# The order of the LayerNorm steps, weight pieces and first score steps in the QKV stage of an attention kernel on eight cores

**Profile.** One profiled execution on the slowest core, in us unless ns is written; L12 is line 12 of the kernel. 1 busy time (PEld: TensorE's weight loads), 2 busy tenths in 40 slices (PEclk: granted clock), 3 DMA queues, 4 the chain that ended last, 5 costly groups with the idle time before them and its releaser, 6 DMA issues.

```text
span 3309.0 us, 66956 instructions; the slowest of 8 cores (3288.4 to 3309.0 us)
## 1 busy us (share of the span) xinstructions
PE 3220.4 (97%) x25736; PEld 1440.6 (44%) x25736; DVE 2203.9 (67%) x2397; ACT 1623.0 (49%) x1744; POOL 174.2 (5%) x141
## 2 busy tenths in 40 slices
PE   7899999989989999999999999999999999999999
PEld 2344444434434444444444444444444444444444
DVE  6445556554667887878888878787787536535463
ACT  3222223222367777777777777777777403112230
POOL 1222222211100000000000000000000000000000
PEclk8999999999999999999999999999999999999999
DMA  7376476666851021210212102121110543683342
GB/s 220 106 210 174 136 219 186 169 168 182 220 159 40 3 66 40 54 53 3 65 40 54 53 16 58 35 54 53 23 58 28 183 125 102 180 249 115 102 137 96
DMA packets 222117, 350.11 MB, mean 106 GB/s; under 512 B 27864, under 2 KB 140504, under 8 KB 215920
## 3 DMA queue, kind: packets, MB, share of 16 engines
q1 hardware_dynamic: 217072, 329.03, 35.6%
q0 software_dynamic: 4736, 16.80, 1.9%
HBM read 234.98 MB, written 110.78 MB: 104 GB/s over the span
## 4 chain that ended last, share of the span: by engine, by line
PE 84%; DVE 5%; DMA 5%; issue 2%; SPq 2%; ACT 1%; DVEq 0%; ACTq 0%
PE ps_s L508 21%; PE ps_a L529 10%; PE ps_c L561 7%; PE ps_s L612 5%; PE ps_s L616 5%; PE ps_s L614 5%; PE ps_a L551 5%; PE ps_x L529 5%; PE ps_x L551 2%; PE ps_s L481 2%; PE ps_s L483 2%; PE ps_s L482 2%; DMA ST_s<-st 1%; SPq L1525 1%; PE ps_a L616 1%
## 5 line engine op out<-in xcount | busy, mean ns | idle before, releaser
L1208 DVE SCALAR_TENSOR_TENSOR plo<-p 128x1024 bf16<-128x1024 f32 x1024 | 1190.8, 1217 | 332.3 <-ACT p L788 331.1
L788 ACT ACTIVATE p<-ps_s,nsh 128x1024 f32<-128x1024 f32 x1024 | 1133.5, 1115 | 429.5 <-PE ps_s L508 417.7
L529 PE MATMUL ps_a<-p,vh 64*128 64x512 bf16 x2752 | 631.3, 385 | 8.7 <-DMA vh<-V_s 6.9
L529 PE MATMUL ps_x<-p,vh 64*128 64x512 bf16 x1344 | 411.1, 385 | 1.0 <-issue 1.0
L508 PE MATMUL ps_s<-qh,kh 64*128 64x512 bf16 x2048 | 400.1, 377 | 4.6 <-ACT p L788 3.5
L508 PE MATMUL ps_s<-qh,kl 64*128 64x512 bf16 x2048 | 401.5, 376 | 0.0
L508 PE MATMUL ps_s<-ql,kh 64*128 64x512 bf16 x2048 | 400.4, 375 | 0.0
L612 PE MATMUL ps_s<-op,wr 128*128 128x512 bf16 x800 | 303.2, 379 | 3.8 <-DVE qb L1275 2.9
L616 PE MATMUL ps_s<-op,wr 128*128 128x512 bf16 x800 | 303.2, 379 | 0.0
L614 PE MATMUL ps_s<-op,wr 128*128 128x512 bf16 x800 | 303.2, 379 | 0.0
L529 PEld LDWEIGHTS ps_a<-p,vh 64*128 64x128 bf16 x2752 | 196.8, 94 | 167.5 <-issue 29.9
(11 more groups left out here) (249 smaller groups left out, 4294.3 us busy)
## 6 DMA issues: line engine op xcount, KB each, us to landing
wr<-WS_s SPq DMA_DIRECT2D x280, 256.0 KB, 2.7
WS_s<-wos SPq DMA_DIRECT2D x20, 1024.0 KB, 7.1
xn<-xN SPq DMA_DIRECT2D x32, 512.0 KB, 9.2
xt<-xT SPq DMA_DIRECT2D x16, 1024.0 KB, 17.7
V_s<-vt SPq DMA_DIRECT2D x16, 1024.0 KB, 4.6
vh<-V_s SPq DMA_DIRECT2D x16, 1024.0 KB, 11.5
WS_s<-woa SPq DMA_DIRECT2D x20, 768.0 KB, 4.6
op<-XO_s SPq DMA_DIRECT2D x14, 1024.0 KB, 8.0
```

The source lines that it names most:

```text
L529: op = tensor.matmul(dst, vh[h % 2][rows, kp + 16 * j], pup[i % PRING][rows, j * 512:(j + 1) * 512, 1], start=(kp == 0 and j == 0), stop=( ...
L788: scalar.activation(out=p32[i % PRING][:], in_=ps_s[i % 2][:], func=AF.Exp, scale=0.125, bias=nsh[:, h // 2:h // 2 + 1]).then_inc(s_p32, 1)
L1208: vector.scalar_tensor_tensor(out=plo[i % PRING][:], in0=p32[i % PRING][:], scalar=PSCALE, in1=pup[i % PRING][:, :, 1], op0=ALU.mult, op1= ...
```

**Old kernel.**

- time, median of 3 runs: 3316.47 us (3311.94 to 3709.29)
- time of the profiled execution: 3310.66 us
- its span, slowest core (core 0): 3309.0 us (cores 3288.4 to 3309.0 us)
- TensorE (PE) busy: 3220.4 us, 97% of the span
- VectorE (DVE) busy: 2203.9 us, 67%
- ScalarE (ACT) busy: 1623.0 us, 49%
- core 0, 180 to 240 us: PE busy: 60.00 us, 284 matmuls, DMA share 0.84
- core 0, 720 to 780 us: PE busy: 50.94 us, 228 matmuls, granted clock 0.91
- core 0, 780 to 840 us: PE busy: 48.98 us, 223 matmuls, granted clock 0.94
- core 0, 920 to 940 us: PE busy: 9.99 us, granted clock 0.74

**Computes.**

```python
xn = _layernorm(x, axis=-1)                       # x: 4 x 4096 x 1024, float32
# attention
qkv = jnp.einsum('bnc,dc->bnd', xn, qkv_w) + qkv_b
qkv = qkv.reshape(B, N, 3, HEADS, HEAD_DIM).transpose(2, 0, 3, 1, 4)
q, k, v = (qkv[0], qkv[1], qkv[2])
attn = softmax(jnp.einsum('bhqd,bhkd->bhqk', q, k) * HEAD_DIM ** (-0.5), axis=-1)
out = jnp.einsum('bhqk,bhkd->bhqd', attn, v)
att = jnp.einsum('bnc,dc->bnd', out.transpose(0, 2, 1, 3).reshape(B, N, C), proj_w) + proj_b
# experts
_, idx = jax.lax.top_k(xn[:, 0, :] @ Wr + br, 2)
h = gelu(jnp.einsum('bsd,bkde->bkse', xn, W1[idx]) + b1[idx])
ffn = sum over k of (jnp.einsum('bkse,bkef->bksf', h, W2[idx]) + b2[idx]) / 2
x = x + att + ffn
```

**Modification.** The last two V tiles (158 and 159) get a score step in front of each: `scores(0)`, tile 158, `scores(1)`, tile 159, on TensorE, and their two exponentials in front of the evacuations of those tiles on ScalarE. The loads of the second head's K, Q and V move behind the last stores of the stage. Rows `xn` of quarters 0 and 1 of a chunk are loaded in the chunk before the one in which they are used (at r == 8), quarters 2 and 3 at r == 1 and not 3. From the second chunk on, each step of the LayerNorm of the next chunk is one tile sooner on VectorE, ScalarE and SyncE. From tile 10 on, the weight pieces are split five tiles ahead and not four. The tiles at which nine gathers, units and sums stand are moved by one.

```diff
-GUARD_AFTER = FIRST[NCH - 1] + 13
+GUARD_AFTER = FIRST[NCH - 1] + 11
...
-    return n + 4 if n < 20 else None
+    return [n + 4] if n < 10 else [14, 15] if n == 10 else [n + 5] if n < 19 else []
...
-UNIT_AT = [35, 43, 52, 60, 66, 83, 91, 95, 99, 105, 109, 115, 121, 125, 131, 137, 141, 144, 147, 150]
-SUMS_AT = [39, 46, 55, 63, 69, 87, 94, 98, 102, 109, 112, 118, 125, 128, 134, 141, 144, 147, 150, 152]
+UNIT_AT = [35, 43, 51, 60, 66, 83, 91, 96, 100, 104, 108, 115, 120, 124, 131, 136, 140, 144, 147, 150]
+SUMS_AT = [39, 46, 54, 63, 69, 87, 94, 98, 102, 108, 111, 118, 124, 127, 134, 140, 143, 147, 150, 152]
...
-GATHER_AT = [33, 41, 48, 57, 65, 82, 89, 90, 96, 100, 104, 111, 114, 120, 127, 130, 136, 142, 145, 148]
+GATHER_AT = [33, 41, 48, 56, 65, 82, 89, 91, 96, 100, 104, 110, 113, 120, 126, 129, 136, 142, 145, 149]
...
# TensorE
+            for n in range(NT):
+                if n >= NT - 2:
+                    scores(n - NT + 2)
+                tile(n)
             for i in range(NS + LB):
-                if i < NS:
+                if 2 <= i < NS:
                     scores(i)
...
# ScalarE
+                if n >= NT - 2:
+                    exps(n - NT + 2)
                 evac_hi(n)
...
-                    if r == 5:
+                    if r == (5 if c == 0 else 4):
                         ln_std(c + 1)
-                    if r == (15 if c in SHIFTED else 10):
+                    if r == (15 if c in SHIFTED else 10 if c == 0 else 9):
                         ln_hi(c + 1, 0)
                         ln_hi(c + 1, 1)
...
# VectorE
+                    early = 0 if c == 0 else 1
-                    if r == 1:
+                    if r == 1 - early:
                         ln_stats(c + 1, 0)
                         ln_stats(c + 1, 1)
...
-                    if r == 4:
+                    if r == 4 - early:
                         ln_mean(c + 1)
-                    if r == 6:
+                    if r == 6 - early:
                         ln_rstd(c + 1)
-                    far = 5 if c in SHIFTED else 0
+                    far = 5 if c in SHIFTED else -early
...
# SyncE
+                if c == 0 and r == 0:
+                    ld_xn(1, 0)
+                    ld_xn(1, 1)
+                    ld_xt(1)
                 if c + 1 < NCH:
-                    if r == 0:
-                        ld_xn(c + 1, 0)
-                        ld_xn(c + 1, 1)
-                        if c not in SHIFTED:
-                            ld_xt(c + 1)
-                    if r == 3:
+                    if r == (3 if c == 0 else 1):
                         ld_xn(c + 1, 2)
                         ld_xn(c + 1, 3)
-                    if r == 7:
+                    if r == 1 and c > 0 and c not in SHIFTED:
+                        ld_xt(c + 1)
+                    if r == (7 if c == 0 else 6):
                         stats_row(c + 1)
+                    if r == 8 and c + 2 < NCH:
+                        ld_xn(c + 2, 0)
+                        ld_xn(c + 2, 1)
...
                     ld_qk(0)
-                    ld_qk(1)
                 if c == NCH - 1 and r == 11:
                     sync.wait_ge(s_vst[0], 16 * NCH)
                     ld_v(0)
-                    ld_v(1)
...
+            ld_qk(1)
+            ld_v(1)
             for P in (2, 7, 4, 3):
```

More of the change, by code:

```diff
@@ L459, in _, with tile @@
                               start=True, stop=True).then_inc(s_b0, 1)
-            for n in range(NT):
+            def tile(n):
                 c, kind, i = TILES[n]
@@ L728, in evac_hi, with exps @@
                 op.then_inc(s_hi, 1)
+            def exps(i):
+                h = head_of(i)
+                if i == 0:
+                    scalar.wait_ge(s_nsh, 1)
+                    scalar.wait_ge(s_esa, 16 * NU)
+                    for j in range(2):
+                        scalar.wait_ge(s_ess[j], 16 * OTHER.count(j == 1))
+                scalar.wait_ge(s_S, i + 1)
+                if i >= PRING:
+                    scalar.wait_ge(s_BC, (i - PRING) // G + 1)
+                scalar.activation(out=p32[i % PRING][:], in_=ps_s[i % 2][:], func=AF.Exp,
+                                  scale=0.125, bias=nsh[:, h // 2:h // 2 + 1]).then_inc(s_p32, 1)
             scalar.wait_ge(s_pool, 1)
@@ L749, in _ @@
                 r = n - FIRST[c]
+                if n >= NT - 2:
+                    exps(n - NT + 2)
                 evac_hi(n)
-                if piece_at(n) is not None:
-                    w_hi(piece_at(n))
+                for w in piece_at(n):
+                    w_hi(w)
                 if n == 1:
@@ L776, in _ @@
                     unit_hi_s(NU - 1)
[L778 to L789, removed]
             def evac_a(n):
@@ L812, in _ @@
                     evac_a(i // NKP - 1)
-                exps(i)
+                if i >= 2:
+                    exps(i)
                 if i % NKP == 11 and i >= NKP:
@@ L1156, in _ @@
                 evac_lo(n)
-                if piece_at(n) is not None:
-                    w_lo(piece_at(n))
+                for w in piece_at(n):
+                    w_lo(w)
                 if n in GRP_AFTER:
```

**Effect.** New time over old: 0.9838, so faster.

The kernel after took 3259.57 us (median of four executions, 3255.5 to 3609.27), beside 3314.2 us for the kernel before. The ratio is 0.9838, with a 95% interval of 0.9813 to 0.9862: 1.6% faster, about 53 us. In every comparison here, executions in which one die showed a lower granted clock and a longer time are left out.

A forecast was written before the change was run, and what follows sets the result against it. The prediction took TensorE to bound the kernel, so that only its idle time could be given back: 16 + 5 + 6 = 27 us, 0.8%, for 3290 us, with 3277 to 3309 us as the range.

The forecast's parts named there:

- the waits that it named: TensorE's waits in the QKV stage and where attention begins: for late chunks, V weight pieces, and the first product with V.
- The sum 16 + 5 + 6: Gains in us from waits for late chunks, V weight pieces and the first product with V: 27 us, 0.8%.
- The late chunks: QKV stage, last chunks: 21.9 us of waits for the normalised chunk's low part; sooner steps and rows give 16 us.
- the early rows: QKV stage: half the rows loaded a chunk ahead, out of its crowded start, raise the gain from 14 to 16 us.
- The weight pieces: QKV stage: TensorE waits 5.5 and 2.8 us for V weight pieces; one tile sooner gives 5 of 8.3 us.
- The end of the stage: First product with V: second head's loads behind the V store end its chain 6 to 9 us sooner; counted 6.
- The other side: SyncE's queue: moved loads hold up stores and evacuations, waits only move, about 3325 us; chance of over 2% slower 0.02.

**Why the prediction was right or wrong.**

The prediction said 3290 us, a gain of 27 us, with a range of 3277 to 3309 us. It was right in direction and in the waits that it named, and wrong in size: the kernel after took 3259.57 us, and the gain of 53 us is twice what was forecast. Between the slowest cores of the two profiles the span fell by 55.1 us, 28 us more than forecast: 16 us of these are busy time of TensorE, for which the sum had no term, and 12 us are idle time, 39.1 us and not 27.

**The main cause of the gain** is that the last three chunks of the QKV stage came late before and come in time after: TensorE's waits for the low part of a chunk fell from 21.9 us to none. In the kernel before, the chain that makes a late chunk ready took longer than TensorE's work on the chunk before it: 97 us from the chunk's first matmul to the first half of the low part. Its largest hold-up was the LayerNorm's rows, half of which were issued 40 us into the chunk, behind stores whose issue took up to 10.12 us; VectorE stood 17.60 us before them. With the whole change the chain took 64 us. Moving only these loads gave 26 of the 53 us and left core 0 without any such wait. But the loads are not needed for it: with the steps one tile sooner alone 17 us were gained, and with every part but the moved loads 44 to 47 us. In that last kernel VectorE still stood 44 us before late rows between 600 and 900 us (51 us before the change), and TensorE's next chunk was ready 4.5 us ahead of time. So the parts overlap, and neither's own size is its share of the whole: the chunks were at most some 9 us late, and each part could cover most of that.

**The step that failed: every wait was counted at its length.** The sum 16 + 5 + 6 held idle time only. In a wait of 9 us the granted clock also fell, from 0.99 (725 to 730 us) to 0.50 (730 to 740 us), and the first matmuls behind it ran at half speed. In the timeline of the kernel before, core 0 (start, length, line), behind one such wait:

```profile
735.39 0.58 PE L481 MATMUL ps_s<-xh,wkh 128*128 128x512 bf16 x1 [9.06 <-DVE xl L1008]
735.77 0.63 PE L482 MATMUL ps_s<-xl,wkh 128*128 128x512 bf16 x1
736.20 0.63 PE L483 MATMUL ps_s<-xh,wkl 128*128 128x512 bf16 x1
...
740.04 0.41 PE L483 MATMUL ps_s<-xh,wkl 128*128 128x512 bf16 x1
740.28 0.38 PE L481 MATMUL ps_s<-xh,wkh 128*128 128x512 bf16 x1
740.50 0.38 PE L482 MATMUL ps_s<-xl,wkh 128*128 128x512 bf16 x1
```

Starts are 0.43 us apart until 740.04 us and 0.22 us after: 1.2 and then 2.4 GHz. For the eleven matmuls at half clock this is 2.3 us. The Trainium skill, "TensorE: Matmul & The Clock Gate", in "What's actually happening", says that an idle TensorE falls to 1.2 GHz and that activity gives back 2.4 GHz, and in "Wait — 56ns, not 53.3ns?" that 512 columns start 426.7 or 215.7 ns apart at the two clocks. This trace agrees with both figures.

Two measurements give the size. Busy time fell by 16.0 us from the slowest core before to the slowest after, for the same matmuls; taken core by core, where both traces have all of them, by 9 to 17 us. And three waits of 9.9 to 12 us put back into the kernel after, 31.9 us in all on one core, raised its busy time by 11.1 us as well; on the six cores that can be compared it was 7 to 11 us, 2.3 to 3.7 us a wait. So 16 us on the slowest core is the term that was missing. The figures were on view: the granted clock was 0.91, 0.94 and 0.74 in just the stretches with the waits.

**The late chunks: right in mechanism, too small.** The forecast took one tile, 5 us, off each wait and 2 us for the early rows, 16 of 21.9 us. All 21.9 us went, with 19.4 us to spare. The early rows were counted too small: measured from the chunk's first matmul, the statistics of the last two quarters began 47.7 us in before and 22.6 us in after, though this step kept its tile, so these 25 us come from the rows and what stood before them in the queue, and only some 8 us of the chain from what follows. Alone, the moved loads gave more than the steps one tile sooner, 26 beside 17 us; on top of all other parts they gave only 7 to 9 us, as little of the wait was then left. The forecast saw the 7.4 us of the load itself and not the time that it had waited to be issued. The wait for the squares of the norms, 4.3 us, was not in the sum and went too; with only the loads of rows moved no core had it either.

**The weight pieces: about right.** 5 of 8.3 us was forecast, and 4.2 us of the wait went on the slowest core; the half clock behind these waits comes on top. With the pieces put back where they had been, beside the lists of units, a core took some 7 us more on average than with only the lists put back. The lists themselves, which the forecast counted at nothing, were worth some 3 us a core.

**The end of the stage: right that V comes sooner, wrong that the scores only change the order.** 6 us was forecast, by the wait for V alone. That wait was 6.9 us on the slowest core and went; so did 3.5 us for which a score step had waited for an exponential, because the exponentials of steps 0 and 1 now run beside tiles 158 and 159. Alone this part gave 6 us; a new wait had come with it, 3.1 us on the slowest core for the first head's Q in front of the early score step. On top of the moved loads of rows it gave 11 us.

**The other side**, that moved loads hold up stores and evacuations, did not come: behind the start of the kernel TensorE waits 0.2 us for an evacuation and never for a chunk, and on core 0 between 600 and 850 us the longest issue of a pair of these loads took 1.4 us after and 6.5 us before.

**What to carry to other kernels.**

In this kernel a wait of TensorE of about 10 us cost its length and 2 to 4 us of half clock behind it: price waits by idle time and by the busy time above full speed together, and look at the granted clock of the stage first. Where an engine waits for a load, look at when the load was issued and not only at how long it took: here a small load behind large transfers in an ordered queue was issued 40 us into its chunk, and loading it a stage ahead was worth more than moving the steps that use it, each alone. Parts that clear the same wait don't add up. When a chain is cleared, another wait (here at the end of the stage) can grow into its place, so judge each part both alone and with the others; a part that looks like the cause may still not be needed, which only the kernel without it shows.

**What the runs showed that was not expected.**

- The same wait can be moved instead of removed: with the steps one tile sooner alone, waits for `xl` fell to 2.5 us on the slowest core, core 2, from 19.8 us on the same core before, while those for the squares of the norms rose from 1.0 to 14.9 us and that for V from 2.0 to 12.6 us.
- Issuing a store of 128 KB took 10.12 us just behind the loads of the chunk's 2 MB and the rows, against 0.3 to 0.4 us elsewhere for stores of the same size. What held it was not measured apart.
- The spread of the cores shrank with the waits, from 20.6 us (3288.4 to 3309.0 us) to 6.8 us (3247.1 to 3253.9 us). Before, the waits for `xl` lay between 17.6 and 24.6 us and those for V between 2.0 and 7.6 us, and the time is that of the slowest core.
